# Cross-attention and quantised feed-forward: the first batch's context split moves into the query-projection block

**Profiler page.** One profiled execution on the slowest core, in us unless ns is written; L12 is line 12 of the kernel. 1 busy time (PEld: TensorE's weight loads), 2 busy tenths in 40 slices (PEclk: granted clock), 3 DMA queues, 4 the chain that ended last, 5 costly groups with the idle time before them and its releaser, 6 DMA issues. The chain is left out here.

```text
span 1143.1 us, 21074 instructions
## 1 busy us (share of the span) xinstructions
PE 1043.1 (91%) x7004; PEld 873.6 (76%) x7004; DVE 804.7 (70%) x1232; ACT 517.2 (45%) x964; POOL 536.7 (47%) x435
## 2 busy tenths in 40 slices
PE   5977999999999999998999998388999999999996
PEld 5876777777777887777777776276888888888885
DVE  7946687677776876877777876588666666666643
ACT  4432554554654655545556445354333333333321
POOL 4011755764656647547657456424333334333311
PEclk9988999999999999999999998699999999999998
DMA  8566265264453562643535517611111122211000
GB/s 286 179 189 171 54 169 142 80 167 110 123 161 97 164 164 75 162 117 99 163 96 150 148 42 256 219 39 46 56 56 65 56 68 69 67 61 56 28 19 28
DMA packets 93213, 128.48 MB, mean 112 GB/s; under 512 B 13680, under 2 KB 52976, under 8 KB 93168
## 3 DMA queue, kind: packets, MB, share of 16 engines
q1 hardware_dynamic: 93168, 127.90, 38.8%
HBM read 63.53 MB, written 27.23 MB: 79 GB/s over the span
## 5 line engine op out<-in xcount | busy, mean ns | idle before, releaser
L911 DVE TENSOR_REDUCE mx<-max_banks 112x1 f32<-112x752 f32 x256 | 233.4, 934 | 71.6 <-PE max_banks L1018 71.3
L857 ACT ACTIVATE probs<-score_bank 125x448 f32<-125x448 f32 x384 | 203.3, 542 | 96.6 <-PE score_bank L1039 92.9
L1039 PE MATMUL score_bank<-qstack,kstack 98*125 98x224 f32 x768 | 152.2, 286 | 1.9 <-ACT probs L857 1.1
L1018 PE MATMUL max_banks<-kstack,qstack 96*112 96x376 f32 x512 | 133.5, 357 | 19.6 <-ACT v_sb L881 11.3
L1039 PEld LDWEIGHTS score_bank<-qstack,kstack 98*125 98x125 f32 x768 | 131.3, 190 | 21.1 <-ACT probs L857 7.3
L95 PE MATMUL gu_banks<-w_hi,yT_hi 128*128 128x512 f32 (+1 forms) x336 | 126.0, 375 | 2.8 <-DVE raw_buf L1514 2.8
L97 PE MATMUL gu_banks<-w_hi,yT_lo 128*128 128x512 f32 (+1 forms) x336 | 124.8, 371 | 0.0
L768 POOL TENSOR_TENSOR half_sum<-probs 125x448 f32<-125x448 f32 x64 | 73.9, 1154 | 98.4 <-ACT probs L857 98.4
L1018 PEld LDWEIGHTS max_banks<-kstack,qstack 96*112 96x112 f32 x512 | 78.8, 179 | 46.9 <-issue 24.2
L760 POOL TENSOR_TENSOR half_sum<-probs 125x672 f32<-125x672 f32 x32 | 57.5, 1795 | 94.2 <-ACT probs L857 94.2
L147 POOL TENSOR_TENSOR code_h<-raw_buf,ninv_h 128x1408 f32<-128x1408 f32 x14 | 37.8, 2698 | 127.1 <-DVE ninv_h L139 127.1
(11 more groups left out here) (134 smaller groups left out, 2383.5 us busy)
## 6 DMA issues: line engine op xcount, KB each, us to landing
kstack<-kT_hi SPq DMA_DIRECT2D x256, 93.8 KB, 2.2
raw_buf<-ctxT SPq DMA_DIRECT2D x8, 1500.0 KB, 7.0
kstack<-kT_lo SPq DMA_DIRECT2D x128, 93.8 KB, 2.2
qstack<-q_s SPq DMA_DIRECT2D x96, 112.0 KB, 2.3
w_s<-w_T SPq DMA_DIRECT2D x33, 256.0 KB, 2.2
wt<-w_items SPq DMA_DIRECT2D x8, 1024.0 KB, 5.5
early_w<-w_s SPq DMA_DIRECT2D x4, 1024.0 KB, 7.7
late_lo<-w_s SPq DMA_DIRECT2D x5, 768.0 KB, 6.8
```

The source lines that it names most:

```text
L857: nc.scalar.activation(probs[:, h, 2 * cp * SQ:2 * (cp + 1) * SQ], score_banks[(HALF * h + cp) % 2][0:CH, 0:2 * SQ], ACT.Exp, scale=SCORE_ ...
L911: nc.vector.reduce_max(mx[:, 2 * h + t:2 * h + t + 1], max_banks[0:QT, t, :, 0:KH], AX.XY).then_inc(max_ready, 1)
L1018: last = nc.tensor.matmul(max_banks[0:QT, t, s, 0:KH], qstack[0:96, g, h, t * QT:(t + 1) * QT], kstack[0:96, g, h, k0:k0 + KH], start=True ...
L1039: last = nc.tensor.matmul(score_banks[(HALF * h + cp) % 2][0:CH, k * SQ:(k + 1) * SQ], kstack[0:STACK, g, h, c * CH:(c + 1) * CH], qstack[ ...
```

**Starting point.**

| what | value |
|---|---|
| median of 3 runs | 1148.27 us (1147.83 to 1149.69) |
| profiled execution | 1144.86 us, span 1143.1 us |
| busy over the span: PE, DVE, ACT, POOL | 91%, 70%, 45%, 47% |
| busy in 24 to 36 us: PE, DVE | 11.74 and 11.14 of 12 us |
| starts of `xT_lo` on DVE, batches 1 to 6 | 19.60, 26.93, 33.67, 41.82, 48.57, 55.43 us |
| last query matmul ends, last query store is issued | 68.47, 70.44 us |
| granted clock 71 to 72, 72 to 78, 78 to 79, 79 to 84 us | 0.96, 0.50, 0.62, 1.00 |
| identity of `attend` done on POOL | 73.27 us |

**Reference program.**

```python
# x: (8, 224, 512) f32, ctx: (8, 750, 512) f32, 16 heads of 32
q = layernorm(x) @ wq.T + bq
k = ctx @ wk.T + bk
v = ctx @ wv.T + bv
p = softmax(q_h @ k_h.T / sqrt(32))          # per head
x = x + concat(p @ v_h) @ wo.T + bo
x = x + fp4_linear(silu(fp4_linear(y, w_gate)) * fp4_linear(y, w_up), w_down)   # y = layernorm(x), 512 -> 1408 -> 512
# fp4_linear: blocks of 16 of both operands are quantised to FP4 and back before the product
```

**Change tried.** The eight low parts of the key and value weights are made by GpSimd instead of VectorE. The first batch's context is split in `prepare`: the high parts on ScalarE after batch 6's queries, the low parts on GpSimd (two chunks) and on VectorE (two chunks, after its last query work). `prepare` no longer waits for its stores; in `attend` the sync engine waits for them before it loads queries, and GpSimd before it writes memory that `prepare` had used. To make room, `kstack` becomes two tensors; the second half's ones are set by eight memsets in `attend`. Cut to its core:

```diff
 # prepare
-            sp.wait_ge(item_stored, 16)
-            sp.wait_ge(first_ctx_loaded, 16)
-            sp.wait_ge(q_stored[0], 32 * (B // 2))
-            sp.wait_ge(q_stored[1], 32 * (B // 2 - 1) + 32 * G)
 # gpsimd
-            for g in range(G):
+            for g in range(G // 2):
                 for h in range(HG):
                     wait(pool, stack_ready, g * HG + h)
-                    pool.memset(kstack[96:STACK, g, h, :].bitcast(F32), 1.0).then_inc(stack_ready, 1)
+                    pool.memset(early_kstack[96:STACK, g, h, :].bitcast(F32), 1.0).then_inc(stack_ready, 1)
+            def weights_lo(n):
+                k, c = divmod(n, KC)
+                pool.wait_ge(w_hi_ready, n + 1)
+                nc.gpsimd.tensor_tensor((wk_lo, wv_lo)[k][:, c, :], wraw_kv[:, k, c],
+                                        (wk_hi, wv_hi)[k][:, c, :].bitcast(F32), ALU.subtract)
+            for n in range(KC + 2):
+                weights_lo(n)
             quant.ratios(pool, 0, 0, wt[:, :], 512)
+            for n in range(KC + 2, 2 * KC):
+                weights_lo(n)
             quant.values(pool, 0, 0, wt[:, :], 512)
+            for c in (0, 2):
+                pool.wait_ge(ctx_hi_ready, c + 1)
+                nc.gpsimd.tensor_tensor(ctx_lo[:, c, :], ctx_raw[:, c, :], ctx_hi[:, c, :].bitcast(F32),
+                                        ALU.subtract).then_inc(ctx_lo_ready, 1)
 # scalar, at the end of the loop over batches
+                if b == B - 2:
+                    act.wait_ge(first_ctx_loaded, 16)
+                    for c in range(KC):
+                        nc.scalar.activation(ctx_hi[:, c, :], ctx_raw[:, c, :], ACT.Copy
+                                             ).then_inc(ctx_hi_ready, 1)
 # vector
-                if b < 4:
-                    weights_lo(b)
...
+            for c in (1, 3):
+                dve.wait_ge(ctx_hi_ready, c + 1)
+                nc.vector.tensor_tensor(ctx_lo[:, c, :], ctx_raw[:, c, :], ctx_hi[:, c, :].bitcast(F32),
+                                        ALU.subtract)
 # attend, sync
             load_items(0)
+            sp.wait_ge(q_stored[0], 32 * (B // 2))
+            sp.wait_ge(q_stored[1], 32 * (B // 2 - 1) + 32 * G)
             for V in range(AHEAD):
                 load_q(0, V)
 # attend, gpsimd
             pool.wait_ge(const_ready, 4)
-            split_ctx(0)
+            pool.wait_ge(q_stored[0], 32 * (B // 2))
+            pool.wait_ge(q_stored[1], 32 * (B // 2 - 1) + 32 * G)
+            pool.wait_ge(item_stored, 16)
+            for g in range(G // 2):
+                for h in range(HG):
+                    wait(pool, ones_ready, g * HG + h)
+                    pool.memset(late_kstack[96:STACK, g, h, :].bitcast(F32), 1.0).then_inc(ones_ready, 1)
 # attend, scalar and vector
-            split_ctx(0)
-            split_first_ctx()
```

More of the change, by code:

```diff
@@ L182, in make_identity, with prepare @@
                        base=0, pattern=[[-1, P]], channel_multiplier=1).then_inc(ready, 1)
-def prepare(nc, x, wqT, bq, wkT, wvT, w_items, wk_hi, wk_lo, wv_hi, wv_lo, q_s, w_s, kstack, qstack,
-            ctxT, ctx_raw):
+def prepare(nc, x, wqT, bq, wkT, wvT, w_items, wk_hi, wk_lo, wv_hi, wv_lo, q_s, w_s, early_kstack,
+            ctxT, ctx_raw, ctx_hi, ctx_lo, ctx_hi_ready, ctx_lo_ready, q_stored, item_stored):
     with ExitStack() as ctx:
@@ L199, in prepare @@
         X_SLOTS = 3
-        wraw = sb("wraw", [P, 3, KC, D])
+        qst_hi, qst_lo = sb("qst_hi", [P, 2, G, SQ], F32R), sb("qst_lo", [P, 2, G, SQ], F32R)
+        w_T = sb("w_T0", [P, KC, P])
+        wraw_kv, wraw_q = sb("wraw_kv", [P, 2, KC, D]), sb("wraw_q", [P, KC, D])
         wq_hi, wq_lo = sb("wq_hi", [P, KC, D], F32R), sb("wq_lo", [P, KC, D], F32R)
@@ L206, in prepare @@
         xT_hi, xT_lo = sb("xT_hi", [P, 2, KC, SQ], F32R), sb("xT_lo", [P, 2, KC, SQ], F32R)
-        qst_hi, qst_lo = sb("qst_hi", [P, 2, G, SQ], F32R), sb("qst_lo", [P, 2, G, SQ], F32R)
         identity, eps = sb("identity0", [P, P]), sb("eps0", [QT, 1])
-        wt, w_T = sb("wt0", [P, 512]), sb("w_T0", [P, KC, P])
+        wt = sb("wt0", [P, 512])
         quant = Quantiser(nc, sb, sem, "w0", 512, 1)
@@ L225, in prepare @@
         q_done, q_hi_ready, q_lo_ready = sem("q_done"), sem("q_hi_ready"), sem("q_lo_ready")
-        q_stored = [sem("q_stored0"), sem("q_stored1")]
-        item_loaded, item_T, item_copied, item_stored = (sem("item_loaded0"), sem("item_T0"),
-                                                         sem("item_copied0"), sem("item_stored0"))
+        item_loaded, item_T, item_copied = sem("item_loaded0"), sem("item_T0"), sem("item_copied0")
         first_ctx_loaded = sem("first_ctx_loaded")
@@ L242, in _ @@
             for c in range(KC):
-                sp.dma_start(wraw[:, 0, c], wqT[c * P:(c + 1) * P, :]).then_inc(wq_loaded[c], 16)
+                sp.dma_start(wraw_q[:, c], wqT[c * P:(c + 1) * P, :]).then_inc(wq_loaded[c], 16)
             sp.dma_start(bq_sb[:, :], bq).then_inc(bq_loaded, 16)
@@ L247, in _ @@
             for k, w in ((1, wkT), (2, wvT)):
-                sp.dma_start(wraw[:, k], w.rearrange("(c p) n -> p c n", p=P)).then_inc(w_loaded[k], 16)
+                sp.dma_start(wraw_kv[:, k - 1], w.rearrange("(c p) n -> p c n", p=P)).then_inc(w_loaded[k], 16)
             sp.dma_start(wt[:, :], w_items[0]).then_inc(item_loaded, 16)
@@ L276, in _ @@
             pool.wait_ge(identity_ready, 2)
-            for g in range(G):
+            for g in range(G // 2):
                 for h in range(HG):
                     wait(pool, stack_ready, g * HG + h)
-                    pool.memset(kstack[96:STACK, g, h, :].bitcast(F32), 1.0).then_inc(stack_ready, 1)
-            pool.wait_ge(stack_ready, G * HG)
+                    pool.memset(early_kstack[96:STACK, g, h, :].bitcast(F32), 1.0).then_inc(stack_ready, 1)
+            pool.wait_ge(stack_ready, G // 2 * HG)
+            def weights_lo(n):
[5 more added lines that the diff above has]
+                weights_lo(n)
             quant.ratios(pool, 0, 0, wt[:, :], 512)
+            for n in range(KC + 2, 2 * KC):
+                weights_lo(n)
             quant.values(pool, 0, 0, wt[:, :], 512)
+            for c in (0, 2):
+                pool.wait_ge(ctx_hi_ready, c + 1)
+                nc.gpsimd.tensor_tensor(ctx_lo[:, c, :], ctx_raw[:, c, :], ctx_hi[:, c, :].bitcast(F32),
+                                        ALU.subtract).then_inc(ctx_lo_ready, 1)
         @block.scalar
@@ L304, in weights_hi @@
                     act.wait_ge(w_loaded[k + 1], 16)
-                    nc.scalar.activation((wk_hi, wv_hi)[k][:, c, :], wraw[:, k + 1, c], ACT.Copy
+                    nc.scalar.activation((wk_hi, wv_hi)[k][:, c, :], wraw_kv[:, k, c], ACT.Copy
                                          ).then_inc(w_hi_ready, 1)
@@ L311, in _ @@
                 act.wait_ge(wq_loaded[c], 16)
-                nc.scalar.activation(wq_hi[:, c], wraw[:, 0, c], ACT.Copy).then_inc(wq_hi_ready, 1)
+                nc.scalar.activation(wq_hi[:, c], wraw_q[:, c], ACT.Copy).then_inc(wq_hi_ready, 1)
             x_hi(0)
@@ L366, in x_lo @@
                         xT_hi[:, b % 2, :, s].bitcast(F32), ALU.subtract).then_inc(xT_lo_ready, 1)
[L368 to L373, removed]
             norm(0)
@@ L377, in _ @@
                 dve.wait_ge(wq_hi_ready, c + 1)
-                nc.vector.tensor_tensor(wq_lo[:, c], wraw[:, 0, c], wq_hi[:, c].bitcast(F32),
+                nc.vector.tensor_tensor(wq_lo[:, c], wraw_q[:, c], wq_hi[:, c].bitcast(F32),
                                         ALU.subtract).then_inc(wq_lo_ready, 1)
@@ L491, in unit_plan, with attend @@
     return plan + main[end:], pieces
-def attend(nc, ctxT, bk, q_s, w_items, w_s, att_s, wk_hi, wk_lo, wv_hi, wv_lo, kstack, qstack,
-           ctx_raw, woT, early_w, wo_raw, wo_loaded, ffw_loaded, bv, att_lo, bv_sb, att_in, bv_loaded,
+def attend(nc, ctxT, bk, q_s, w_items, w_s, att_s, wk_hi, wk_lo, wv_hi, wv_lo, early_kstack, qstack,
+           ctx_hi, ctx_lo, ctx_hi_ready, ctx_lo_ready, q_stored, item_stored, ctx_raw, woT, early_w,
+           wo_raw, wo_loaded, ffw_loaded, bv, att_lo, bv_sb, att_in, bv_loaded,
            sums_s, recip_s, att_r, r_in, att_scaled):
@@ L509, in sem @@
             return ctx.enter_context(nc.semaphore(name))
-        ctx_hi, ctx_lo = sb("ctx_hi", [P, KC, SK], F32R), sb("ctx_lo", [P, KC, SK], F32R)
+        late_kstack = sb("late_kstack", [STACK, G // 2, HG, SK], F32R)
         kT_hi, kT_lo = sb("kT_hi", [P, 2, SK], F32R), sb("kT_lo", [P, 2, SK], F32R)
@@ L537, in attend @@
         const_ready, bk_loaded = sem("const_ready"), sem("bk_loaded")
-        ctx_loaded, ctx_hi_ready = sem("ctx_loaded"), sem("ctx_hi_ready")
-        ctx_lo_ready, first_odd_ready = sem("ctx_lo_ready"), sem("first_odd_ready")
+        ctx_loaded, ones_ready = sem("ctx_loaded"), sem("ones_ready")
         piece_done, k_hi_ready, k_split, v_ready = (sem("piece_done"), sem("k_hi_ready"),
```

(36 more changed lines are left out.)

**After the run.** About level: a run takes 0.4% less time than it did.

The changed kernel takes 1143.31 us (median of 20 runs, 1139.2 to 1146.51) against 1147.83 us before (20 runs beside it): a ratio of 0.996, 95% interval 0.995 to 0.997, or 4.5 us less. The profiled execution took 1140.85 us with a span of 1139.0 us, 4.0 and 4.1 us less than before. VectorE's busy time fell from 804.7 to 798.1 us and GpSimd's rose from 536.7 to 543.6 us.

A forecast was written before the change was run, and what follows sets the result against it. VectorE was taken to bound the query projections, and a chain of stores, block end and context split the hand-over. Savings of 3, 2.8 and 0.4 us sum to 6.2 us, giving 1142 us, range 1138.8 to 1145.6.

The forecast's parts named there:

- both mechanisms: VectorE no longer sets the pace of the query projections; TensorE's idle chain before the key projection gets shorter.
- one of the terms: First piece of the key projection: no wait for its third and fourth chunk, 0.4 us more saved.
- The projections: Query projections: four pairs of 1.28 us leave VectorE, about 0.6 us saved in each of five batches, 3 us.
- The hand-over: Between last query projection and attention: of 6.81 us idle, last stores or low parts and identity remain; 2.8 us saved.
- The first key piece: Start of the key projection: no wait for third and fourth chunk, 0.4 us saved, matmuls still beginning at low clock.
- The way to the other side: Projections: GpSimd's eight subtractions hold VectorE 11 us against 5.1 saved, time about 1151 us; chance of slower 0.05.

**Why the prediction was right, and where a size was off.**

The forecast was 1142 us, 6.2 us less, in a range of 1138.8 to 1145.6; measured were 1143.31 us, 4.5 us less (ratio 0.996, 0.995 to 0.997), and in a second set 1143.75 against 1148.84 us, 5.1 us less. The direction and both mechanisms held; one of the terms had the wrong sign. Put right, the sum is 2.77 and 2.64 less 0.59 us, 4.8 us at the first stack of keys.

**The main cause.** The change moved the weights' low parts from VectorE to GpSimd, and the context's split and the store waits out of the hand-over between the projections and the attention. It lets TensorE begin the first key projection at 69.88 us instead of 75.28, 5.40 us earlier, and about half of that comes from each of its two sides. With the weights' low parts put back on VectorE alone, the keys began at 72.50 us, 2.6 us later than with the whole change, and the kernel took 1146.32 us. With the context split and the store waits both put back, and the weights left on GpSimd, TensorE was idle for 6.63 us instead of 4.17, and the kernel took 1147.67 us. The kernel before, beside both, took 1148.2 us, and the changed kernel 1143.31 and 1143.75 in its two sets.

**The projections: 3 us forecast, 2.77 measured.** VectorE did set the pace: without the weights' four pairs of 1.28 us the projections end at 65.70 us instead of 68.47, and with them put back at 68.34. In a batch in which nothing else is added TensorE's interval fell from 6.74 us, with a wait for VectorE, to 6.14 without one, near the 6.2 that the forecast gave TensorE alone; VectorE's own fell to 5.74. The forecast took 0.6 us off each of five batches and none where an item is quantised. Measured between the transposes of neighbouring batches it was 0.08, 0.60, 0.63, 0.42 and 0.69 us, and 0.35 ahead of them, so the total fits better than its parts. The 0.63 belongs to a batch that quantises (8.16 to 7.53 us), into which VectorE came 1.9 us earlier (31.74 instead of 33.67); its own interval there rose from 8.15 to 8.43 us, since two small operations that took 0.18 us each take 0.81 and 0.82 beside GpSimd's subtractions, and 0.18 again with the subtractions put back on VectorE. An earlier first matmul, 12.78 us instead of 13.38, isn't where the gain comes from: with sixteen memsets again instead of eight it started at 13.39 us and the projections still ended at 65.86.

**The hand-over: 2.8 us forecast, 2.64 measured.** Idle time fell from 6.81 to 4.17 us. What is left is what the forecast named: the last store's issue and VectorE's two low parts, which end together at 68.4 us, then the restart and the identity. With the split alone put back it was 5.21 us, with the store wait alone 5.60, with both 6.63. So both links counted, 1.04 and 1.43 us, and they add up; moving either alone would have left the other's part.

**The first key piece: 0.4 us more forecast, 0.6 us lost. This step failed.** The forecast took it that the key matmuls would begin at the low clock as before and finish sooner, since no chunk is waited for. The wait did go: before, it took about 0.5 us out of the first piece (two matmuls came 0.64 and 0.48 us after the one ahead of them, where the others came after 0.31). But the clock was back at its high level 3.5 us after TensorE's start before, and 5.4 us after it in the changed kernel (5.5 in a second trace of it). In the kernel before, the clock fell near 71.9 us and half of the 6.8 us of low clock was spent idle; now it fell near 68.4 us for as long, and TensorE was at work again by 69.88. So more of the low stretch lies under matmuls, which follow each other after 0.31 us there and 0.17 at the high clock: 16 of the first 24 instead of 9. The first piece took 4.22 us instead of 4.25, and the second 2.62 instead of 2.01. From the start of the keys to the first stack (the first DMA of projected keys into `kstack`) the kernel needs 8.09 us instead of 7.50, and 4.81 us of the 5.40 are left there.

**From there to the end.** The first turn of the softmax's maxima on TensorE comes 5.1 us earlier, and the last store of the attention 4.0 us earlier (715.2 instead of 719.2 us), the end of the span 4.1. The rest of the difference is no cost that I can tie to the change: two executions of the changed kernel with the same first 93 us differed by 3.4 us at the end, with mean clocks of 0.973 and 0.969.

**The way to the other side** was that GpSimd's subtractions would hold VectorE for 11 us. It appeared in small: about 1.3 us in the two small operations of the batch that quantises. Elsewhere GpSimd's eight subtractions (1.27 us each) mostly ran beside operations of VectorE that they didn't slow: the statistics of x took 1.28 us for two beside them too. The Trainium skill, on the page "SBUF — State Buffer" in its section on SBUF's two separate sides, says that VectorE and GpSimd share one pair of ports, which one of them holds for a whole instruction, and that only some forms of VectorE's instructions need it. The traces agree: a subtraction of 750 columns with two SBUF inputs took VectorE 2.26 us beside GpSimd's subtraction and 0.89 alone.

What isn't settled: why the clock falls and rises when it does, and so how much of the 4.5 us hangs on it. With both parts of the hand-over put back the low clock reached even 6.4 us into the keys and fell again 3.5 us earlier than in the changed kernel, and the first turn of the maxima came 4.45 us later for 2.46 us of idle time.

**What to carry to other kernels.**

At a hand-over between blocks list every link that TensorE waits for, the stores' landing and the operand's split alike: here putting either back cost TensorE 1.0 to 1.4 us, and the two added up. An earlier start needn't be worth its full time when TensorE starts inside a low-clock stretch (here 0.6 of 5.4 us went back): read the granted clock behind the start, before and after, and count the matmuls there at half speed. When work moves from VectorE to GpSimd, look at which operations of VectorE it will run beside, not at the moved time alone.

**What the runs showed of the hardware.**

- Memsets on GpSimd, which read nothing, doubled VectorE's two normalising operations: 2.01 us beside sixteen memsets (12.7 us of them), 1.00 us when eight had ended at 7.87 us, and 2.02 us with sixteen again.
- The same forms of operation suffer again beside GpSimd's subtractions (`TENSOR_SCALAR` of 32 columns: 0.18 to 0.81 us, and 0.18 again without the subtractions), while `BATCH_NORM_STATS2` kept its 1.28 us.
- TensorE's idle time of 4.17 us was enough for the clock to drop to 0.50 near 68.4 us, 2.7 us after its last matmul; before the change it dropped 3.5 us after it, and with the split alone put back it was still at 1.00 up to about 71.3 us, 5 us after it. In these three traces it then stayed low for 6.8 us (68.4 to 75.2, 71.9 to 78.8 and 71.3 to 78.1), and with both parts of the hand-over put back for 10.2 us (68.3 to 78.6).
- Single runs of one kernel spread over 7 us (1139.2 to 1146.5), with mean clocks of 0.966 to 0.973, the higher clocks mostly going with the shorter times. Effects of 1 us are better read from the times of events in the trace than from medians.
